# A three-layer interaction kernel: part 2 spread by TensorE, and layer 0 of part 3 behind two groups

**Profile.** One profiled execution on the slowest core, in us unless ns is written; L12 is line 12 of the kernel. 1 busy time (PEld: TensorE's weight loads), 2 busy tenths in 40 slices (PEclk: granted clock), 3 DMA queues, 4 the chain that ended last, 5 costly groups with the idle time before them and its releaser, 6 DMA issues.

```text
span 323.0 us, 6668 instructions
## 1 busy us (share of the span) xinstructions
PE 301.6 (93%) x2756; PEld 200.4 (62%) x2756; DVE 281.1 (87%) x160; ACT 154.2 (48%) x411; POOL 236.5 (73%) x159
## 2 busy tenths in 40 slices
PE   4998597689899999899999999999999999999997
PEld 2686474455565666466666666666666666666665
DVE  0279798799999989999999999999999998999631
ACT  1145231837182728345463539273655738271513
POOL 4777775476888997999758885899789864638640
PEclk9999989999999999999999999999999999999999
DMA  6375969976849696969459684959294957700000
GB/s 198 80 232 173 377 216 406 371 311 226 350 139 396 185 355 226 353 237 371 186 200 378 208 360 146 402 204 397 51 391 169 323 235 265 306 2 0 2 0 0
DMA packets 22367, 76.14 MB, mean 236 GB/s; under 512 B 4705, under 2 KB 11617, under 8 KB 14530
## 3 DMA queue, kind: packets, MB, share of 16 engines
q1 hardware_dynamic: 12354, 70.20, 55.9%
q10 hardware_dynamic: 5888, 4.47, 4.6%
q0 software_dynamic: 4096, 1.06, 3.3%
HBM read 73.61 MB, written 2.10 MB: 234 GB/s over the span
## 4 chain that ended last, share of the span: by engine, by line
PE 51%; DVE 25%; POOL 7%; DMA 6%; issue 6%; ACT 3%; SPq 0%; DVEq 0%; ACTq 0%
PE ps_y L672 45%; DVE z L435 24%; POOL x L337 7%; DMA x_rows<-x 2%; DMA wide<-x_rows 2%; PE ps_mlp L601 2%; DMA x<-in_tables_dram,idx 2%; DVE pooled L381 1%; ACT ps_x L490 1%; PE ps_mlp L594 1%; DMA ids<-in_ids_dram 1%; PE ps_mlp L596 1%; ACT x_copy L490 1%; PE ps_y L699 1%; PE ps_mlp L605 0%
## 5 line engine op out<-in xcount | busy, mean ns | idle before, releaser
L435 DVE TENSOR_TENSOR z<-ps_x,wide 128x2048 f32<-128x2048 f32 (+1 forms) x121 | 254.6, 2161 | 15.1 <-ACT wide L469 4.5
L672 PE MATMUL ps_y<-z,w 128*64 128x256 f32 (+1 forms) x2048 | 222.0, 368 | 14.8 <-DVE z L435 14.1
L672 PEld LDWEIGHTS ps_y<-z,w 128*64 128x64 f32 x2048 | 140.5, 137 | 87.7 <-DVE z L435 16.4
L337 POOL DMA_INDIRECT x<-in_tables_dram,idx x128 | 121.6, 950 | 36.4 <-issue 35.1
L353 POOL TENSOR_TENSOR z_own<-x_copy,wide 128x2048 f32<-128x2048 f32 x25 | 114.1, 4569 | 34.2 <-ACT x_copy L490 23.5
L490 ACT ACTIVATE ps_x<-ps_y 64x256 f32<-64x256 f32 (+1 forms) x128 | 44.4, 347 | 90.3 <-PE ps_y L672 87.6
L672 PE MATMUL ps_y<-z_own,w 128*64 128x256 f32 x400 | 47.3, 379 | 0.0
L672 PEld LDWEIGHTS ps_y<-z_own,w 128*64 128x64 f32 x400 | 28.6, 137 | 14.5 <-POOL z_own L353 0.2
L490 ACT ACTIVATE x_copy<-ps_y 64x256 f32<-64x256 f32 x96 | 36.3, 378 | 2.4
L490 ACT ACTIVATE both<-ps_y 64x256 f32<-64x256 f32 (+1 forms) x68 | 24.9, 366 | 1.7
L490 ACT ACTIVATE x<-ps_y 64x256 f32<-64x256 f32 (+1 forms) x34 | 12.4, 366 | 26.5 <-PE ps_y L672 26.0
(11 more groups left out here) (42 smaller groups left out, 66.3 us busy)
## 6 DMA issues: line engine op xcount, KB each, us to landing
wide<-x_rows SPq DMA_DIRECT2D x60, 1024.0 KB, 9.4
base<-x_rows SPq DMA_DIRECT2D x15, 256.0 KB
wide<-x_rows SPq DMA_DIRECT2D x6, 512.0 KB, 5.2
x<-in_tables_dram,idx POOLq DMA_INDIRECT x128, 4.2
x_rows<-x ACTq DMA_DIRECT2D x15, 128.0 KB, 2.0
w<-in_w_dram ACTq DMA_DIRECT2D x1, 1024.0 KB, 6.1
top<-in_W_top_dram ACTq DMA_DIRECT2D x1, 512.0 KB
top1a<-in_W_top_dram ACTq DMA_DIRECT2D x1, 256.0 KB
```

Of the source, the lines that this page charges most:

```text
L337: nc.gpsimd.indirect_dma_start(x0[:, n * D:(n + 1) * D], None, ins["tables"], bass.IndirectOffsetOnAxis(ap=idx[:, n:n + 1], axis=0)).then_ ...
L435: nc.vector.tensor_tensor(z[:, n % ZSLOTS, :, 0:pw], one.unsqueeze(1).broadcast_to([P, 4, pw]), by_tile(tiles(part, a, b), part), ALU.mult ...
L672: mm = nc.tensor.matmul(ps_y[K * c:K * c + K, bank, 0:half], weights, moving[:, c * half:(c + 1) * half], start=t == 0, stop=t == total - 1)
```

**Starting point.**

| what | value |
|---|---|
| median of 3 runs | 326.41 us |
| profiled execution, its own time | 325.06 us |
| its span in the profile | 323.0 us |
| TensorE matmul busy | 301.6 us (93%) |
| VectorE busy | 281.1 us (87%) |
| GpSimd busy | 236.5 us (73%) |
| ScalarE busy | 154.2 us (48%) |
| mean granted TensorE clock | 0.995 |
| read from HBM | 73.61 MB |

**Task.**

```python
e = stack([tbl_f[ids[:, f]] for f in range(32)], axis=1)     # 512 x 32 x 16, float32
x0 = xk = e
for W in (W0, W1, W2):                                       # 32 x (32 | 64 | 64) x 64
    xk = relu(einsum('bmd,bhd,mhk->bkd', x0, xk, W))
    outs.append(sum(xk, axis=2))                             # over d
h = concatenate(outs + [dense_ctx], axis=1)                  # 512 x 208
h = maximum(h @ W_top1 + b_top1, 0)                          # 512
h = maximum(h @ W_top2 + b_top2, 0)                          # 256
y = h @ W_top3                                               # 512 x 1
```

**Change tried.** TensorE spreads `base` and wide group 0 of part 2 as well (`EARLY` is 3). Part 2 has 512 columns, so its four wide tiles fill one PSUM bank each; they go by turns through the bank of layer 1 and one bank of layer 2, and ScalarE copies each. VectorE sets the gathered rows apart ahead of the last group of layer 1 of part 1, and TensorE spreads at the same place. The loads of base and group 0 of part 2 from the scratch are gone; its groups 1 to 3 are still loaded. Layer 0 of part 3 comes behind two groups of layer 1 of part 2 instead of three.

```diff
-EARLY = 2
+EARLY = 3
-INSIDE = {(0, 1): 2, (0, 3): 3}
+INSIDE = {(0, 1): 2, (0, 3): 2}
-BASE_AFTER = {(1, 1): 2, (2, 1): 3, (1, 2): 4} | {...}
+BASE_AFTER = {(2, 1): 3, (1, 2): 4} | {...}
+def tiles_spread(end):
+    return sum(2 if SIZES[n] == 4 else 4 for n in range(end))
...
+        def spread_bank(part, k):
+            return ps_x1 if part == 2 and k % 2 == 0 else ps_x2[:, k % 2]
...  # SyncE
             load_wide(1, 1, 4)
+            sp.wait_ge(rows_parked[2], 16)
+            load_wide(2, 1, 4)
             for part in range(EARLY, PARTS):
                 load_base(part)
                 load_wide(part, 0, 4)
...  # VectorE
                 if product == (1, 0, 0):
                     set_apart(1)
+                if product == (1, 1, 3):
+                    set_apart(2)
...  # ScalarE
             def copy_spread(part):
-                for k in range(2):
-                    act.wait_ge(spread, 3 * part + k + 1)
-                    nc.scalar.activation(tiles(part, 2 * k, 2 * k + 2), ps_x2[:, k, 0:2 * width(part)],
+                banks = tiles_spread(part + 1) - tiles_spread(part)
+                each = 4 // banks
+                for k in range(banks):
+                    act.wait_ge(spread, tiles_spread(part) + part + k + 1)
+                    nc.scalar.activation(tiles(part, each * k, each * k + each),
+                                         spread_bank(part, k)[:, 0:each * width(part)],
                                          ACT.Copy).then_inc(spread_copied, 1)
...
+                    if part == 1:
+                        act.wait_ge(spread_copied, tiles_spread(EARLY))
...
+                if (layer, part) == (1, 0):
+                    copy_spread(2)
+                if (layer, part) == (1, 1):
+                    square_spread(2)
...  # TensorE, spread_part
-                for k in range(2):
-                    for t in (2 * k, 2 * k + 1):
-                        mm = nc.tensor.matmul(ps_x2[:, k, t % 2 * pw:(t % 2 + 1) * pw],
+                for k in range(banks):
+                    if k >= 2:
+                        pe.wait_ge(spread_copied, tiles_spread(part) + k - 1)
+                    for n in range(each):
+                        t = each * k + n
+                        mm = nc.tensor.matmul(spread_bank(part, k)[:, n * pw:(n + 1) * pw],
                                               picks[:, 4 * (t + 1):4 * (t + 1) + P], apart[part], start=True, stop=True)
                     mm.then_inc(spread, 1)
...  # TensorE, products
+                if product == (1, 1, 3):
+                    spread_part(2)
```

More of the change, by code:

```diff
@@ L84 @@
 PARK_AFTER = {(1, 0): 2, (2, 0): 3, (2, 1): 4} | {(1, n): n + 2 for n in range(3, PARTS - 2)}
-BASE_AFTER = {(1, 1): 2, (2, 1): 3, (1, 2): 4} | {(2, n - 1): n + 2 for n in range(3, PARTS - 2)}
+BASE_AFTER = {(2, 1): 3, (1, 2): 4} | {(2, n - 1): n + 2 for n in range(3, PARTS - 2)}
 SUM01_AFTER = ({(2, 0, 0): 0, (2, 1, 0): 1, (1, 3, 1): 2} | {(1, n, 0): n - 1 for n in range(4, PARTS)}
@@ L217, in build @@
         picks, mask = x3[:, 0:WINDOW + P], x3[:, WINDOW + P:WINDOW + P + C]
-        apart = [hid1[:].rearrange("p q n -> p (q n)")[:, n * width(0):(n + 1) * width(0)] for n in range(EARLY)]
+        apart = [hid1[:].rearrange("p q n -> p (q n)")[:, first:first + width(n)]
+                 for n, first in ((0, 0), (1, width(0)), (2, 0))]
         y_row = pooled2[96:97, :]
@@ L402, in set_apart @@
                     dve.wait_ge(picks_in, 16)
+                if part == 2:
+                    dve.wait_ge(spread, tiles_spread(2) + 2)
                 dve.wait_ge(rows_in[part], 16 * SIZES[part])
@@ L421, in _ @@
                 if g == 0 and layer == 0 and part < EARLY:
-                    dve.wait_ge(spread, 3 * (part + 1))
+                    dve.wait_ge(spread, tiles_spread(part + 1) + part + 1)
                 elif g == 0 and layer == 0:
@@ L429, in _ @@
                 if g == 0 and part < EARLY:
-                    dve.wait_ge(spread_copied, 2 * (part + 1))
+                    dve.wait_ge(spread_copied, tiles_spread(part + 1))
                 else:
@@ L481, in copy_base @@
                 pw = width(part)
-                act.wait_ge(base_in[part % 2], 16 * (part // 2))
+                act.wait_ge(base_in[part % 2], 16 * ((part - EARLY) // 2 + 1))
                 act.wait_ge(z_vector, vector_done(0, part - 1))
@@ L626, in spread_part @@
                 if part > 0:
-                    pe.wait_ge(spread_copied, 2 * part)
+                    pe.wait_ge(spread_copied, tiles_spread(part))
                     pe.wait_ge(square_ready, part)
                 pw = width(part)
-                for k in range(2):
-                    for t in (2 * k, 2 * k + 1):
-                        mm = nc.tensor.matmul(ps_x2[:, k, t % 2 * pw:(t % 2 + 1) * pw],
+                banks = tiles_spread(part + 1) - tiles_spread(part)
+                each = 4 // banks
+                for k in range(banks):
[4 more added lines that the diff above has]
+                        mm = nc.tensor.matmul(spread_bank(part, k)[:, n * pw:(n + 1) * pw],
                                               picks[:, 4 * (t + 1):4 * (t + 1) + P], apart[part], start=True, stop=True)
```

**Effect.** New time over old: 0.9947, so faster.

Over 20 runs of each, the changed kernel takes 324.65 us (323.3 to 326.37) and the kernel before 326.54 us; the ratio is 0.9947, with a 95% interval of 0.9929 to 0.9966. That is 1.7 us by the ratio, 1.9 us by the medians. The profiled execution is shorter by less: its span is 322.5 us (own time 324.46) against 323.0 (325.06), so one pair of traces accounts for only 0.5 us of the gain. The profiled execution of the kernel before was 1.5 us faster than that kernel's median, that of the change only 0.2 us; what the other executions of the kernel before lose besides, no trace here shows. The traces are read here for where things moved, not for the size of the whole gain.

What follows compares the result with a forecast made beforehand. Transfers were taken to bound the kernel up to about 60 us, with VectorE and TensorE together behind them. Layer 1 of part 3 starting 2.2 us sooner took 326.4 to 324.2 us, range 322.2 to 326.6.

Steps and rivals of the forecast that it cites:

- Part 3 parked (written to the scratch) near 42 us, its first wide group there at 49: Load queue of the ramp: 1.31 MB less, 3.4 us at 390 GB/s; first wide group at 49 instead of 52.1 us.
- ScalarE sends part 4's rows off ahead of part 3's base, so the base comes near 49.8 us: ScalarE before copying part 3's base: part 4's gathers run beside part 3's load, 5.7 us a landing, base near 49.8.
- TensorE has room for the spreading, some 5.4 us: TensorE, 35 to 40 us: idle 3.6 of 5 us at clock 0.88, so about 5.4 us of added passes fit.
- Layer 1 of part 3 near 56.5 us, with no hole ahead of it: VectorE: layer 1 of part 3 starts 2.2 us before 58.72, without the 1.96 us hole ahead of it.
- The sum: VectorE after part 3's base near 49.8: layer 0 multiply 2.3 us, two groups of part 2's layer 1 4.5, ending near 56.5.
- The rest moves up by as much, 2.2 us: Kernel after layer 1 of part 3 starts: work unchanged, so the end moves from 326.4 to 324.2 us.
- Slower through late parking, 330 us: Spreading holds back layers 1 and 2 of parts 1 and 0; part 3 parked about 4 us later; slower by over 1% 0.11.

**Why the prediction was right, and where it missed.**

The main cause is the transfer of part 2's base and first wide group, 1.31 MB, that no longer stands ahead of part 3's rows. With those two loads put back and nothing else changed, the kernel took 327.57 us, a ratio of 1.0036 (0.9999 to 1.0073) to the kernel before, where the change has 0.9947 (0.9929 to 0.9966). The engines' side of the change, with TensorE busy and at full clock from 35 to 40 us, was still in that kernel: VectorE began layer 0 of part 2 1.7 us sooner than before, and then stood idle for 6.62 us until part 3's first wide group had landed. The difference in time is not the loads' alone, since TensorE's idle time of 7 us there was followed by a clock of 0.50.

- **Part 3 parked (written to the scratch) near 42 us, its first wide group there at 49.** The first half is borne out: the base of part 3, which waits for the parking, was asked for at 42.27 and 43.77 us in two profiles of the change, 45.27 before. The wide group was issued at 42.90 in the first and took 6.1 us, so it was there at 49.0; in the second it came near 50. The 128 KB of rows had waited beside a transfer 1.31 MB longer. The Trainium skill, "DMA: Bandwidth & Descriptors", section "Issuing engines are not separate DMA queues", says that transfers started by different engines run on the same 16 engines and interleave. The trace agrees: ScalarE's 128 KB of part 4, sent off during SyncE's load of part 3, took 9.9 us to land, where the median over all parts is 2.4.
- **ScalarE sends part 4's rows off ahead of part 3's base, so the base comes near 49.8 us.** Seen in one of two profiles: the copy of the base ran from 48.97 to 49.57 behind a wait of 3.93 us for part 4's gather, and VectorE's multiply began at 49.66. In the other profile the gathers came 2 us sooner and the wide group was last, with the multiply at 50.09; its time hardly differs.
- **TensorE has room for the spreading, some 5.4 us.** Borne out, though not at the place that was read for it: the spreading took 4.7 us, from 29.60 to 34.26, and the matmuls that it pushed back filled the stretch from 35 to 40 us (busy 5.00 us instead of 1.41). VectorE's multiply of layer 0 of part 2 waited 0.22 us instead of 2.31.
- **Layer 1 of part 3 near 56.5 us, with no hole ahead of it.** This step missed: it came at 57.79 and 57.49, with holes of 1.45 and 0.71. The sum (49.8, 2.3 and 4.5 us, which add to 56.6) counted VectorE's multiplies alone and left out what TensorE takes for layer 0 of part 3. VectorE waited for part 3 after two groups, so TensorE stood idle from 49.1 to 52.1, and behind that its granted clock averaged 0.58: layer 0 took 4.08 us instead of 2.39. With the hole filled by unused matmuls the clock stayed at 1.00. The Trainium skill, "TensorE: Matmul & The Clock Gate", section "Loop structure matters more than you think", has TensorE fall to half its clock where a long wait for a transfer stands between its matmuls. The trace agrees, with 0.58 behind the hole and 1.00 ahead of it; here TensorE waited for VectorE, and VectorE, by way of ScalarE, for part 4's last gather.
- **The rest moves up by as much, 2.2 us.** It moves up together, but in the traces by less: layer 1 of part 3 starts 0.9 us sooner, VectorE then waits 0.33 us for part 4's first wide group, and its run of multiplies starts 0.51 us sooner at 68 us (68.22 against 68.73) and 0.51 us sooner at 96 us.
- **Slower through late parking, 330 us.** Did not happen: ScalarE sent part 3's rows off at 39.08 us, against 38.87 before.

The forecast of 324.2 us is 0.45 us from the measured 324.65, and that closeness is partly luck. The sum had 2.2 us at layer 1 of part 3, the traces show 0.9 us there and 0.5 us at the end, and the medians lie 1.9 us apart. The profiled execution of the kernel before was 1.5 us faster than its median; where its other executions lose that time is not known.

Also not settled is what became of the rest of the 3.0 us that part 3's parking gained. Two places show in the traces of the change, the fallen clock and part 4's rows, which land behind part 3's whole load. Filling the hole with unused matmuls gave a ratio of 0.9932, and parking part 4 earlier besides 0.991. Putting layer 0 of part 3 behind three groups again gave 0.9893 and 0.9934 in two comparisons; it left the clock at 1.00 from 50 to 55 us, but in one of its two profiles the clock fell to 0.66 from 60 to 65. The second of these was measured beside the change (0.9943), and the difference is within the intervals. So the order behind two groups isn't what makes the kernel faster, and whether it costs anything remains open. The order alone, without the spreading, was not run, nor were the two loads put back under the order of three.

**What to carry to other kernels.**

Where the parts of a pipeline follow one another through a full transfer queue, as here, price the making of one part's data on an engine with room by what its bytes held up in the next part (here 3.0 us at the next small transfer, which had waited for the queue to drain), and not only by the wait that it takes away at its own place. Prove it by putting the bytes back without their use. Then follow the gain from stage to stage before calling it time won: here 3.0 us in the middle of the ramp were 0.5 us at the end of the same pair of traces, and 1.7 to 1.9 us over all runs.

**What the runs showed of the hardware.**

- Behind a hole of 3.0 us on TensorE the next 20 matmul records took 4.08 us instead of 2.39, at a granted clock of 0.58. With the two loads put back the hole was 7 us, and the granted clock was 0.50 from 54 to 60 us. A hole of 2.34 us, with layer 0 of part 3 behind three groups, was followed by 0.66 from 60 to 65 us in one profile and by 1.00 in another.
- Small transfers beside a large one landed late: 5.42 us for the last gather of part 4 (median 4.7), 9.9 us for the 128 KB of its rows (median 2.4).
- Nine pairs of unused matmuls took 4.06 us at a clock of 1.00, 0.45 us a pair; three such pairs near the start of the kernel had taken 1.51 us, 0.50 a pair.
